# One transfer a term for the codes of a round, routing moved in chunk 0, and other moves in the front of a token-mixing and expert kernel

## The chip, the cores and the metric

The kernel runs on one core of a Trainium2 chip. The metric is device microseconds of one execution. The engines are named as in the profile: PE (TensorE, its weight loads apart as PEld), DVE (VectorE), ACT (ScalarE), POOL (GpSimd) and SP (SyncE, which here only issues transfers). Times within the profiled execution are microseconds from the start of its span.

## What is computed

4 sequences of 1024 tokens with 256 channels, all in float32. The input is normalised, then goes through two branches whose outputs are added to it: an RWKV-6 mixer (attention side) and a layer of 8 experts of which each token takes one.

```python
xn = layernorm(x)
# attention side
b_a = shift(xn) - xn
h   = tanh((xn + b_a * miu_x) @ A)          # 5 terms of rank 32: the "codes"
miu = einsum(h, Bp) + lam                   # 5 terms of 256
w_in, k_in, v_in, r_in, g_in = xn + b_a * miu
w = td_miu + tanh(w_in @ tdA) @ tdB
k = k_in @ Wk.T * exp(min(w, 0)); v = v_in @ Wv.T; r = r_in @ Wr.T
g = tanh(g_in @ Wg1) @ Wg2
y = wkv6(r, k, v, w, u)                     # recurrence along the tokens, 4 heads of 64
att = (groupnorm(y) * gamma + beta) * g @ Wo.T
# expert side
p = softmax(xn @ Wr + br); e = argmax(p)
ffn = (relu(xn @ W1[e] + b1[e]) @ W2[e] + b2[e]) * p[e]
out = x + att + ffn
```

## The kernel before

**Front.** The 4096 tokens are taken in 8 rounds `j` of 512 (4 tiles of 128). In a round DVE takes the statistics (`moments`, line 685), POOL the power -1/2 of the variances (`inverse_deviation`), DVE and ACT write the normalised rows (`normalise`), PE transposes them, ACT copies them out (`columns`), DVE adds the shifted rows (`shifted`), PE makes the codes and the router's logits (`ln_codes`, `ln_logits`), and ACT and DVE split the codes into a high and a low term (`codes`, `low_codes`), each of 128 partitions (4 tiles of 32 rows) by 640. Each term has two buffers, taken by turns, so a buffer is written anew only when the transfer that keeps its contents has landed: ACT waits for `ch0` or `ch1`, DVE for `cl0` or `cl1`.

**Codes through DRAM.** SP copies the normalised rows of a round to DRAM (`xkr`, line 1536, 512 KB) and then keeps the codes (`keep_codes`, line 1482): four transfers of 32 partitions for the high term (`cdh_d`) and four for the low term (`cdl_d`), 80 KB each. The high term of the last round is kept from ACT's queue. When all that a unit needs has landed, `codes(u, c)` (line 1491) reads it back, four transfers, into the tile `cd`, from which PE makes the mixtures (`mixed`). `codes(0, 0)` needs rounds 0 to 6 and the even buffers, `codes(1, 0)` round 7 as well. On SP's queue follow the 16 loads of the experts' weights `w1` and `w2`, 512 KB each, then `codes(0, 1)`.

**Chunks.** The sequences are cut in 8 chunks of 128 tokens and in 2 units `u` of two sequences. In chunk 0 the mixtures, key, value, receptance and gate of unit 0 are made with nothing else running, and DVE does the routing in between: `probabilities`, `totals_of_tiles`, `tiles_of_experts`, `places`, `slots`, `places_of_tiles`; PE counts the tokens of each expert (`counts`) and ACT copies the counts out (`counted`). POOL then scatters the tokens' rows and probabilities to their slots in `tile_d` in DRAM, 32 indirect transfers (line 1455) with `difference(0, 1)` after number 18, reads the result back to `of_row`, and DVE makes the rows of the expert tiles from it (`rows_of_tiles`). The levels (`level`, lines 882 and 889, and `grow`) build the decayed products within a chunk.

**Halves.** From there the work goes in 14 halves `h`, each with one unit and chunk, the levels of the other unit, and up to three of the 39 expert tiles (`tokens`, `hidden`, `down` on PE). `EACH` says how many: none in half 0, two in halves 4, 7, 10 and 13, three elsewhere. A half with two tiles leaves out the first of its three places. The order on each engine is written out by hand, and each engine works strictly in that order; waits are on semaphores.

Of the kernel before, what the change touches and what calls it, by code (L numbers as in the profile page):

```python
# [6 lines left out]
F32 = mybir.dt.float32  # L7
# [17 lines left out]
LORA, NS = 32, 5  # L25
# [14 lines left out]
EACH = [0 if h == 0 else 2 if h > 3 and h % 3 == 1 else 3 for h in range(NU - 2)]  # L40
# [28 lines left out]
CSN, CRN = 64, 64  # L69
# [17 lines left out]
def program(nc, io):  # L87
    with ExitStack() as ctx:
# [78 lines left out]
        cdh_d = nc.dram_tensor("cdh_d", [LORA, CODES], F32, kind="Internal").ap()  # L167
        cdl_d = nc.dram_tensor("cdl_d", [LORA, CODES], F32, kind="Internal").ap()
# [72 lines left out]
        def kept(d, j, t):  # L241
            return d[:, TC5 * (4 * j + t):TC5 * (4 * j + t + 1)]
# [38 lines left out]
        def tensor_program(pe):  # L281
# [334 lines left out]
            counts()  # L616
# [4 lines left out]
            mixed(0, 0, 3)  # L621
            pe.wait_ge(s["wvc"], 1)
# [60 lines left out]
        def vector_program(dve):  # L683
# [78 lines left out]
            def probabilities():  # L762
                dve.wait_ge(s["exp"], 1)
                step(6, dve.tensor_reduce(m1, ex, AX.X, ALU.add))
                dve.reciprocal(m1, m1).then_inc(s["step"])
                dve.wait_ge(s["step"], 7)
                dve.tensor_tensor(ex, ex, bcast(m1, E), ALU.mult).then_inc(s["ve"])
                dve.wait_ge(s["ve"], NJ + 1)
                dve.tensor_reduce(prob[:, :], ex, AX.X, ALU.max).then_inc(s["ve"])
                dve.wait_ge(s["ve"], NJ + 2)  # L770
                dve.tensor_tensor(oh, ex, bcast(prob[:, :], E), ALU.is_equal).then_inc(s["ve"])
                dve.wait_ge(s["ve"], NJ + 3)
                dve.wait_ge(s["c2"], 80)
                dve.tensor_tensor(oh, oh, rank8, ALU.mult).then_inc(s["ve"])
                dve.wait_ge(s["ve"], NJ + 4)
                dve.tensor_reduce(m1, oh, AX.X, ALU.max).then_inc(s["ve"])
                dve.wait_ge(s["ve"], NJ + 5)
                dve.tensor_tensor(oh, rank8, bcast(m1, E), ALU.is_equal).then_inc(s["step"])
# [192 lines left out]
            def half(h):  # L971
# [24 lines left out]
                if fb is not None:  # L996
                    expert_out(fb)
                if h == 0:
                    rows_of_tiles()
                affine(u, c)  # L1000
                levels(*v, 5)
# [11 lines left out]
            for j in range(NJ):  # L1013
                normalise(j)
                if j:
                    shifted(j - 1)
                if j + 1 < NJ:
                    moments(j + 1)
                if j > 1:
                    low_codes(j - 2)  # L1020
                if j == 2:
                    weights()
                elif j == 4:
                    centred()
# [11 lines left out]
            totals_of_tiles()  # L1036
            mixed(0, 0, 2)
            added(0, 0, 2)
            tiles_of_experts()
            key(0, 0)  # L1040
            mixed(0, 0, 3)
            added(0, 0, 3)
            places()
            slots()
            places_of_tiles()
            mixed(0, 0, 4)
# [47 lines left out]
        def scalar_program(act):  # L1094
# [221 lines left out]
            for t in range(4):  # L1316
                act.dma_start(kept(cdh_d, j, t), codes_h[j % 2][LORA * t:LORA * (t + 1), :]).then_inc(s[f"ch{j % 2}"], 16)
# [3 lines left out]
            counted()  # L1321
            decay_down(0, 0)
            decay(0, 0)
            bonus(0, 0)
            act.wait_ge(s["bst"], 1)
# [40 lines left out]
        def gpsimd_program(pool):  # L1366
# [48 lines left out]
            def half(h):  # L1415
# [10 lines left out]
                deviation(u, c)  # L1426
                if h == 0:
                    tokens(0)
                    tokens(1)
# [4 lines left out]
                if c + 1 + u < NCH:  # L1434
                    difference(1 - u, c + 1 + u)
                if fc is not None:
                    expert_rows(fc)
# [16 lines left out]
            for t in range(NT):  # L1454
                pool.indirect_dma_start(tile_d, bass.IndirectOffsetOnAxis(entry[:, t:t + 1], 0), kept_of[:, t, :], None).then_inc(s["kept"], 16)  # L1455
                if t == 18:
                    difference(0, 1)
            pool.wait_ge(s["kept"], 16 * NT)
# [19 lines left out]
        def sync_program(sp):  # L1478
# [3 lines left out]
            def keep_codes(j):  # L1482
                if j < NJ - 1:
                    sp.wait_ge(s["hi"], j + 1)
                    for t in range(4):
                        sp.dma_start(kept(cdh_d, j, t), codes_h[j % 2][LORA * t:LORA * (t + 1), :]).then_inc(s[f"ch{j % 2}"], 16)
                sp.wait_ge(s["lo"], j + 1)
                for t in range(4):
                    sp.dma_start(kept(cdl_d, j, t), codes_l[j % 2][LORA * t:LORA * (t + 1), :]).then_inc(s[f"cl{j % 2}"], 16)

            def codes(u, c):
# [3 lines left out]
                for k in range(4):  # L1495
                    src = (cdl_d if k % 2 else cdh_d).rearrange("r (s b t) -> r s b t", s=NS, b=NB)
                    sp.dma_start(cd[LORA * k:LORA * (k + 1), u, :, :].rearrange("r s (b n) -> r s b n", b=UB),
# [35 lines left out]
            for j in range(NJ):  # L1533
                sp.wait_ge(s["xna"], j + 1)
                sp.wait_ge(s["xnd"], j + 1)
                sp.dma_start(xkr[j, :, :, :], xtok[:, 4 * j:4 * j + 4, :]).then_inc(s["xk"], 16)
                keep_codes(j)

                if j > 5:
                    u = j - 6  # L1540
# [84 lines left out]
```

## Time and profile before

| | us |
|---|---|
| median of 3 runs | 694.54 (694.14 to 694.78) |
| the profiled execution | 696.46 |
| its span | 695.1 |
| PE busy | 595.3 (86%) |
| DVE busy | 430.3 (62%) |
| ACT busy | 274.5 (39%) |
| POOL busy | 222.4 (32%) |

The span is what the profile covers of its execution; the remaining 1.4 us lie around it. Busy shares are means over stages that are limited by different things: the front up to 75 us, chunk 0 up to about 192 us, the halves, and the tail.

### The profile page before, as it was taken

To read this page: it belongs to the slowest core of one execution; us is meant where nothing else is said; L and a number is where in the kernel's file an instruction comes from. 1 tells how busy PE (TensorE), PEld (TensorE's weight loads), DVE (VectorE), ACT (ScalarE), POOL (GpSimd) and SP (SyncE) were. 2 spreads that over 40 slices of the span, in tenths; PEclk is the share of its full clock that TensorE was granted. 3 is DMA by queue.
4 is the path that set the end of the run, shared out by engine and by line. 5 is a ranking of instruction groups with operands and counts; after the bars stand their busy time and mean duration, and the time that the engine had idled before them with its cause. 6 is when DMAs were issued, how large, how long until landed. Compare 5 with 4: busy or idle time off the path is not lost.

```text
span 695.1 us, 20016 instructions
## 1 busy us (share of the span) xinstructions
PE 595.3 (86%) x7986; PEld 498.2 (72%) x7986; DVE 430.3 (62%) x1091; ACT 274.5 (39%) x580; POOL 222.4 (32%) x178
## 2 busy tenths in 40 slices
PE   2995551648799999989999989999989999989785
PEld 2884340537588888878888878888778888877674
DVE  5884450634767676766767676767666667676432
ACT  3773110021245454525353525353525353525331
POOL 3130046071323333323333323333313333322413
PEclk9998585676899999999999999999989999999988
DMA  9977793180222333322323322333222333121322
GB/s 279 261 200 216 215 366 68 44 252 3 63 46 63 55 70 62 63 40 62 63 62 63 62 40 63 62 63 63 62 40 62 63 63 62 24 40 25 62 32 31
DMA packets 62989, 61.48 MB, mean 88 GB/s; under 512 B 7345, under 2 KB 57266, under 8 KB 62754
## 3 DMA queue, kind: packets, MB, share of 16 engines
q1 hardware_dynamic: 48834, 44.99, 23.7%
q0 software_dynamic: 12896, 14.50, 14.5%
q8 instruction: 65, 1.06, 0.7%
q10 hardware_dynamic: 1168, 0.71, 0.4%
q14 instruction: 26, 0.21, 0.1%
HBM read 41.36 MB, written 23.14 MB: 93 GB/s over the span
## 4 chain that ended last, share of the span: by engine, by line
PE 70%; issue 9%; DVE 7%; POOL 4%; DMA 4%; another core or an unknown queue 3%; SPq 2%; ACT 1%; DVEq 0%; ACTq 0%; POOLq 0%
PE F L552 10%; PE F L544 10%; PE LL L433 9%; PE G L372 8%; PE YB L521 4%; PE G L388 4%; PE YB L477 3%; PE G L342 3%; PE YB L475 3%; PE YB L502 2%; PE G L403 2%; PE YB L506 2%; DVE mix L854 2%; POOL tile_d L1455 2%
## 5 line engine op out<-in xcount | busy, mean ns | idle before, releaser
L1407 POOL DMA_INDIRECT out<-ys,dst_row x39 | 65.4, 1676 | 197.6 <-DVE ys L969 158.1
L889 DVE COPY_PREDICATED AP_<-msk,LL 128x256 f32<-128x256 uint32 x96 | 51.2, 533 | 56.9 <-PE LL L433 32.0
L433 PEld LDWEIGHTS LL<-R,K 64*64 64x64 f32 x3072 | 56.8, 140 | 35.3 <-issue 21.5
L854 DVE SCALAR_TENSOR_TENSOR mix<-G,vec,ba 128x256 f32<-128x256 f32 x160 | 69.6, 477 | 17.1 <-issue 9.2
L433 PE MATMUL LL<-R,K 64*64 64x32 f32 x3072 | 67.5, 227 | 14.7 <-DVE D L907 8.9
L544 PEld LDWEIGHTS F<-xsT,w1s 128*128 128x128 f32 x624 | 73.7, 192 | 6.5 <-issue 5.4
L544 PE MATMUL F<-xsT,w1s 128*128 128x128 f32 x624 | 78.1, 278 | 0.0
L552 PE MATMUL F<-w,hsT 128*128 x312 | 77.2, 391 | 0.8 <-ACT hsT L1254 0.8
L342 PE MATMUL G<-cd,bst 128*128 128x256 f32 x160 | 41.7, 350 | 40.2 <-issue 23.0
L1254 ACT ACTIVATE hsT<-F,b1c 128x128 f32<-128x128 f32 x156 | 44.8, 372 | 62.7 <-PE F L544 62.7
L552 PEld LDWEIGHTS F<-w,hsT 128*128 128x128 f32 x312 | 58.3, 193 | 9.1 <-issue 1.4
L905 DVE TENSOR_TENSOR R<-R,D 128x256 f32<-128x256 f32 x112 | 48.6, 434 | 23.9 <-issue 19.3
L1393 POOL DMA_INDIRECT xs<-xn_d,src_row x39 | 44.6, 1143 | 51.8 <-PE F L533 41.2
L342 PEld LDWEIGHTS G<-cd,bst 128*128 128x128 f32 x160 | 26.3, 199 | 44.9 <-issue 23.6
L862 DVE TENSOR_TENSOR mix<-mix,xnT 128x512 f32<-128x512 f32 x80 | 55.2, 690 | 2.0
L1385 POOL TENSOR_TENSOR gn<-gn,small 128x8 f32<-128x8 f32 x16 | 26.9, 1680 | 69.8 <-DVE gn L942 69.7
L969 DVE SCALAR_TENSOR_TENSOR ys<-F,of_row,b2t 128x256 f32<-128x256 f32 x39 | 18.9, 484 | 47.9 <-PE F L552 46.9
L906 DVE TENSOR_TENSOR K<-K,D 128x256 f32<-128x256 f32 x112 | 46.6, 416 | 0.0
L1247 ACT ACTIVATE w1s<-w 128x1024 f32 x39 | 41.8, 1072 | 3.2 <-issue 2.9
L1236 ACT ACTIVATE xsT<-F 128x256 f32<-128x256 f32 x39 | 15.0, 384 | 67.8 <-PE F L533 67.8
L1381 POOL TENSOR_TENSOR ba<-xnT 128x512 f32<-128x512 f32 x16 | 17.8, 1115 | 63.9 <-DVE mix L854 63.6
L477 PE MATMUL YB<-V,AT 128*128 128x64 f32 x256 | 38.0, 274 | 0.0
(148 smaller groups left out, 1109.3 us busy)
## 6 DMA issues: line engine op xcount, KB each, us to landing
w<-in_W SPq DMA_DIRECT2D x16, 512.0 KB, 7.6
cd<-cdh_d SPq DMA_DIRECT2D x32, 160.0 KB
cd<-cdl_d SPq DMA_DIRECT2D x32, 160.0 KB
b2t<-in_b SPq DMA_DIRECT2D x39, 128.0 KB
w<-in_x SPq DMA_DIRECT2D x8, 512.0 KB, 9.3
xn_d<-w SPq DMA_DIRECT2D x8, 512.0 KB
out<-in_x SPq DMA_DIRECT2D x8, 512.0 KB
out<-res POOLq DMA_DIRECT2D x16, 256.0 KB, 4.5
```

The lines of the kernel that those rows point to most:

```text
L342: i1 = pe.matmul(bk[:, cc * UN:(cc + 1) * UN], bst[:, n, cc * P:(cc + 1) * P], cd[:, u, n, :].bitcast(F32R), start=True, stop=True)
L372: i1 = pe.matmul(bank(u, c, name)[:, co * UN:(co + 1) * UN], w[:, cc, co * P:(co + 1) * P], mixed_in(u, c, n, cc), start=(cc == 0), stop=( ...
L433: i1 = pe.matmul(pairs[at, (h * CC + cc) * UB + b, 0:LEAF if li == 0 else LEAF // 2], keys[rows, cc, b, at], now, start=True, stop=True, t ...
L477: i1 = pe.matmul(Y[:, at + HEAD * h:at + HEAD * (h + 1)], AT[:, u, h, cc, b, :], V[:, u, b, cc * P + h * HEAD:cc * P + (h + 1) * HEAD], st ...
L544: i1 = pe.matmul(FB[:, k * P:(k + 1) * P], w1s[:, cc, k, :], xsT[:, cc, :], start=(cc == 0), stop=(cc == 1))
L552: i1 = pe.matmul(FB[:, 0:C], hsT[:, k, :], w2[:, bass.ds(number[f] * (HC * C) + k * C, C)], start=(k == 0), stop=(k == HC - 1))
L854: i1 = dve.scalar_tensor_tensor(mixed_in(u, c, n, cc), bk[:, cc * UN:(cc + 1) * UN], cvec(LAM + CC * n, cc), ba[:, cc, :, :].rearrange("p ...
L862: dve.tensor_tensor(buf, buf, xunit(u, c, 1), ALU.add).then_inc(s["x"])
L889: dve.copy_predicated(to, m, pairs[:, :, 0:LEAF // 2].rearrange("p g (n t) -> p g n t", t=B)).then_inc(s["a"])
L905: dve.tensor_tensor(r2, r2, bcast(tt[:, :, 0], B), ALU.mult)
L906: dve.tensor_tensor(k2, k2, bcast(tt[:, :, 1], B), ALU.mult)
L1407: pool.indirect_dma_start(io["out"], bass.IndirectOffsetOnAxis(dst_row[:, f:f + 1], 0), ys[:, f % 2, :], None, compute_op=ALU.add).then_in ...
```

## The change

Five edits, made together:

- The two DRAM tensors of the codes become one, `cd_d`, with the low term's rows below the high term's. A term of a round is kept by one transfer of 128 partitions, and `codes` reads back with two transfers of 64 partitions instead of four of 32. On SP the codes of round `j - 1` are kept after the row copy of round `j`.
- `moments(j + 1)` comes ahead of `normalise(j)` on DVE.
- In chunk 0 `counts` and `counted` come later, the last six steps of `probabilities` (as `largest`) go behind `mixed(0, 0, 2)`, `totals_of_tiles` and `tiles_of_experts` go behind `added(0, 0, 3)`, and `places`, `slots` and `places_of_tiles` behind `mixed(0, 0, 4)`.
- The power of the first group norm, `deviation(0, 0)`, goes from half 0 to behind scatter 28; the gathers `tokens(0)` and `tokens(1)` go behind `difference(1, 1)`, and `rows_of_tiles` behind level 5 of half 0.
- `EACH` gives two tiles to half 1 and three to half 4.

```diff
-EACH = [0 if h == 0 else 2 if h > 3 and h % 3 == 1 else 3 for h in range(NU - 2)]
+EACH = [0 if h == 0 else 2 if h % 3 == 1 and h != 4 else 3 for h in range(NU - 2)]
...
-CSN, CRN = 64, 64
+CSN, CRN = 16, 32
...
-        cdh_d = nc.dram_tensor("cdh_d", [LORA, CODES], F32, kind="Internal").ap()
-        cdl_d = nc.dram_tensor("cdl_d", [LORA, CODES], F32, kind="Internal").ap()
+        cd_d = nc.dram_tensor("cd_d", [2 * LORA, CODES], F32, kind="Internal").ap()
...
-        def kept(d, j, t):
-            return d[:, TC5 * (4 * j + t):TC5 * (4 * j + t + 1)]
+        def kept(term, j):
+
+            return cd_d[LORA * term:LORA * (term + 1), 4 * TC5 * j:4 * TC5 * (j + 1)].rearrange("r (t n) -> t r n", n=TC5)
...
             mixed(0, 0, 1)
-            counts()
             decay_down(0, 0)
             mixed(0, 0, 2)
             decay_up(0, 0)
             key(0, 0)
             mixed(0, 0, 3)
+            counts()
...
+
+            def largest():
                 dve.wait_ge(s["step"], 7)
...
-                if h == 0:
-                    rows_of_tiles()
-                affine(u, c)
-                levels(*v, 5)
+                affine(u, c)
+                levels(*v, 5)
+                if h == 0:
+                    rows_of_tiles()
...
-            for j in range(NJ):
-                normalise(j)
-                if j:
-                    shifted(j - 1)
+            normalise(0)
+            moments(1)
+            for j in range(1, NJ):
+                if j == 1:
+                    normalise(1)
                 if j + 1 < NJ:
                     moments(j + 1)
+                if j > 1:
+                    normalise(j)
+                shifted(j - 1)
...
             added(0, 0, 1)
-            totals_of_tiles()
             mixed(0, 0, 2)
+            largest()
             added(0, 0, 2)
-            tiles_of_experts()
             key(0, 0)
             mixed(0, 0, 3)
             added(0, 0, 3)
+            totals_of_tiles()
+            tiles_of_experts()
+            mixed(0, 0, 4)
             places()
             slots()
             places_of_tiles()
-            mixed(0, 0, 4)
             added(0, 0, 4)
...
-            for t in range(4):
-                act.dma_start(kept(cdh_d, j, t), codes_h[j % 2][LORA * t:LORA * (t + 1), :]).then_inc(s[f"ch{j % 2}"], 16)
+            act.dma_start(kept(0, j), codes_h[j % 2]).then_inc(s[f"ch{j % 2}"], 16)
...
-                deviation(u, c)
-                if h == 0:
-                    tokens(0)
-                    tokens(1)
+                if h:
+                    deviation(u, c)
...
                     difference(1 - u, c + 1 + u)
+                if h == 0:
+                    tokens(0)
+                    tokens(1)
...
                 if t == 18:
                     difference(0, 1)
+                elif t == 28:
+                    deviation(0, 0)
...
-                    for t in range(4):
-                        sp.dma_start(kept(cdh_d, j, t), codes_h[j % 2][LORA * t:LORA * (t + 1), :]).then_inc(s[f"ch{j % 2}"], 16)
+                    sp.dma_start(kept(0, j), codes_h[j % 2]).then_inc(s[f"ch{j % 2}"], 16)
                 sp.wait_ge(s["lo"], j + 1)
-                for t in range(4):
-                    sp.dma_start(kept(cdl_d, j, t), codes_l[j % 2][LORA * t:LORA * (t + 1), :]).then_inc(s[f"cl{j % 2}"], 16)
+                sp.dma_start(kept(1, j), codes_l[j % 2]).then_inc(s[f"cl{j % 2}"], 16)
...
-                for k in range(4):
-                    src = (cdl_d if k % 2 else cdh_d).rearrange("r (s b t) -> r s b t", s=NS, b=NB)
-                    sp.dma_start(cd[LORA * k:LORA * (k + 1), u, :, :].rearrange("r s (b n) -> r s b n", b=UB),
+                src = cd_d.rearrange("r (s b t) -> r s b t", s=NS, b=NB)
+                for k in range(2):
+                    sp.dma_start(cd[2 * LORA * k:2 * LORA * (k + 1), u, :, :].rearrange("r s (b n) -> r s b n", b=UB),
                                  src[:, :, UB * u:UB * (u + 1), c * P:(c + 1) * P]).then_inc(s[f"cr{u}"], 16)
...
-            for j in range(NJ):
-                sp.wait_ge(s["xna"], j + 1)
-                sp.wait_ge(s["xnd"], j + 1)
-                sp.dma_start(xkr[j, :, :, :], xtok[:, 4 * j:4 * j + 4, :]).then_inc(s["xk"], 16)
-                keep_codes(j)
-
-                if j > 5:
-                    u = j - 6
+            for j in range(NJ + 1):
+                if j < NJ:
+                    sp.wait_ge(s["xna"], j + 1)
+                    sp.wait_ge(s["xnd"], j + 1)
+                    sp.dma_start(xkr[j, :, :, :], xtok[:, 4 * j:4 * j + 4, :]).then_inc(s["xk"], 16)
+                if j:
+                    keep_codes(j - 1)
+
+                if j > 6:
+                    u = j - 7
```

## Rows read from the trace of the kernel before

**Rows 1.** The page: span, then PE, DMA share and GB/s in forty slices
```profile
span 695.1 us, 20016 instructions
...
PE   2995551648799999989999989999989999989785
...
DMA  9977793180222333322323322333222333121322
GB/s 279 261 200 216 215 366 68 44 252 3 63 46 63 55 70 62 63 40 62 63 62 63 62 40 63 62 63 63 62 40 62 63 63 62 24 40 25 62 32 31
```
**Rows 2.** Chain of waits, whole span: start, us, what
```profile
60.83 14.47 issue
...
104.15 18.80 another core or an unknown queue
...
272.63 1.78 PE G L372 x8
...
306.10 1.78 PE G L372 x8
...
340.79 1.78 PE G L372 x8
```
**Rows 3.** Timeline, SP's queue: start, us, engine, line, out<-in, how many
```profile
27.13 0.37 SPq L1536 DMA_DIRECT2D xn_d<-w  x1
...
27.55 2.58 SPq L1486 DMA_DIRECT2D cdh_d<-cd  x4
...
66.20 2.02 SPq L1489 DMA_DIRECT2D cdl_d<-cd  x4
...
69.62 0.67 SPq L1497 DMA_DIRECT2D cd<-cdh_d  x1
...
71.68 0.63 SPq L1497 DMA_DIRECT2D cd<-cdl_d  x1
```
**Rows 4.** Timeline of the front: ACT, PE, DVE; in brackets the idle time before
```profile
34.22 0.74 ACT L1121 ACTIVATE cd<-R 128x640 fp32r<-128x640 f32 x1 [0.83 <-DMA cdh_d<-cd]
...
46.85 2.39 PE L312 MATMUL YB<-D,tg 128*32 128x128 f32 x80
...
52.35 2.39 PE L312 MATMUL YB<-D,tg 128*32 128x128 f32 x80
...
59.13 0.82 DVE L718 TENSOR_TENSOR cd<-R,cd 128x640 fp32r<-128x640 f32 x1 [2.85 <-DMA cdl_d<-cd]
```
**Rows 5.** DMA issues: count, KB each, median us from issue to landing
```profile
cdl_d<-cd SPq DMA_DIRECT2D x32, 80.0 KB, 2.1
...
of_row<-tile_d POOLq DMA_DIRECT2D x1, 39.0 KB, 2.2
```
**Rows 6.** DMA queues from 66.4 to 69.4: packets, MB, share of 16 engines
```profile
q1 hardware_dynamic: 315, 0.52, 57.6%
q10 hardware_dynamic: 90, 0.15, 14.4%
```
**Rows 7.** Timeline of chunk 0, DVE: routing, and the first level
```profile
79.33 1.10 DVE L783 TENSOR_TENSOR_SCAN res<-res 128x32 f32<-128x32 f32 x8
...
81.98 0.42 DVE L790 TENSOR_TENSOR w1s<-res,AT 128x256 f32<-128x256 f32 x1
...
83.30 0.17 DVE L794 TENSOR_SCALAR small<-small 128x8 f32<-128x8 f32 x1
...
95.02 0.74 DVE L882 COPY_PREDICATED AP_<-msk,LL 128x512 f32<-128x512 uint32 x1 [0.30 <-PE LL L433]
```
**Rows 8.** Timeline: last scatter, read back, power of half 0, rows of tiles
```profile
156.43 1.07 POOL L1455 DMA_INDIRECT tile_d<-kept_of,entry  x1 [0.30 <-issue]
...
158.92 0.59 POOL L1459 DMA_DIRECT2D of_row<-tile_d  x1 [1.43 <-DMA tile_d<-kept_of,entry]
...
176.63 1.68 POOL L1385 TENSOR_TENSOR gn<-gn,small 128x8 f32<-128x8 f32 x1 [16.14 <-DVE gn L942]
...
180.82 0.18 DVE L821 CAST src_row<-of_row 128x39 int32<-128x39 f32 x1
```

More of the change, by code:

```diff
@@ L1320, in scalar_program @@
             act.wait_ge(s["w"], 256)
-            counted()
             decay_down(0, 0)
@@ L1324, in scalar_program @@
             bonus(0, 0)
+            counted()
             act.wait_ge(s["bst"], 1)
```

## The prediction, made before the change was run

> **What bounds the kernel now.** I read the page first: the span and the forty slices [rows 1]. From slice 11 on (counted from 0, 17.4 us each) PE is busy 9 tenths or more almost everywhere, and the fourteen halves there are paced by PE. Slices 3 to 10, some 140 us, are the part in which PE stands still for long, and every edit but one lies in them. So I read the chain of waits next [rows 2]. It has two long stretches without PE before 160 us: 14.47 us from 60.83, between PE's last round of the front and the first `mixed` of chunk 0 at 75.30, and 18.80 us from 104.15, while GpSimd sends the first 19 of its 32 scatters.
>
> Whose the first stretch is, the timeline of SP's queue shows [rows 3]. SP issues the first row copy (`xkr`) only at 27.13, when its loads are out, and then needs 2.58 us for the four `cdh_d` transfers of a round and about as much for the four `cdl_d`. With the row copy that is more than 5 us of issuing a round, and it never catches up: the last four of round 6 go out from 66.20 to 68.22, the four reads of `codes(0, 0)` from 69.62 to 72.30, and PE starts at 75.30. PE had made the codes of round 6 by 54.74 [rows 4]. The rows of ACT and DVE there show the same lag further back: they wait for a keep to land before they may overwrite a code buffer, 0.83 us early and 2.85 us late in the front. So what ends last before chunk 0 is the chain code made, code kept, code read back.
>
> **One transfer a term.** Eight issues of a round become two. SP's issuing falls from about 5.4 us to about 1.3 us a round, and SP is no longer what the codes wait for. (The keep of a round now stands on SP behind the row copy of the next, whose rows are written well before; that costs nothing.) What is late next is the transfer itself. Before, each of the four carried 80 KB [rows 5], 32 partitions to 32 rows of DRAM, the same count outermost on both sides. The new one carries 320 KB, and its sides differ: 128 partitions in SBUF, and in DRAM a view `t r n` whose outermost count is 4. No transfer in the trace of before has such a pair, so its cost is bounded from both sides. Either it is cut over all 16 engines like its predecessors (20 KB an engine), or only into the 4 parts that both outermost counts can be divided by, 80 KB on each of 4 engines with 12 standing by. The rows don't decide between the two. I take the second, because the only price that the trace has for a keep at full width was paid by a shape with 32 outermost on both sides, the new shape has just that feature changed, and a cut by whole outermost blocks is the simple way to share it out. The Trainium skill ("DMA: Bandwidth & Descriptors", Why a DMA increments its semaphore by 16 and not by 1) says outright that the number of engines is the largest up to 16 that divides the slowest count of both patterns, which gives 4 here; no run shown so far tests it. By its other advice, to coalesce small transfers into one large one (Rules for kernel authors), the sum would be that of the first rival.
>
> The price of 80 KB on one engine: in slice 5 all 16 are 9 tenths busy or more and move 366 GB/s [rows 1], 22.9 GB/s each, so 81,920 B take 3.6 us. The nearest window in which keeps dominate gives a slower figure [rows 6]: 57.6% and 14.4% of 16 engines over 3 us are 34.6 engine-us for 0.67 MB, so 4.2 us. The quick end is 3.2 us (25.6 GB/s; an estimate, a tenth above the slice). I take 3.6, since the four engines would be kept full as in slice 5, and keep both ends. A row copy of 512 KB stays on 16 engines: 32 KB each, 1.4 us.
>
> Now the queue of those four engines. The first keep had landed by 34.2 [rows 4]; I let keeps begin at 33.5, behind the loads and the first two row copies. Before `codes(0, 0)` they must pass the 14 keeps of rounds 0 to 6, six more row copies, and the high term of round 7, which ACT issues in the meantime: 33.5 + 15 x 3.6 + 6 x 1.4 = 95.9. A round then costs these engines 2 x 3.6 + 1.4 = 8.6 us, above the 5.5 us that lie between PE's codes of one round and of the next, 46.85 and 52.35 [rows 4], so they set the front's pace: ACT stands at `ch`, DVE at `cl`, and behind ACT's wait stand `columns` and so PE's codes, behind DVE's `shifted` and `moments`. From the end of the last keep's issue (68.22) to PE's first `mixed` (75.30) were 7.1 us, 2.7 of them four read issues, of which two remain: 5.5 without the last transfer itself. First `mixed` at 101.4 instead of 75.30: **+26.1 us** (by 3.2 us a keep +20, by 4.2 us +35). The reads themselves have 64 partitions outermost on both sides and stay wide. The bulk loads of `w1` and `w2` and `codes(1, 0)` follow on SP at the same distance as before, so what comes after moves along.
>
> **Statistics one round ahead.** It takes DVE's wait for GpSimd's power off the path of a round. With the keeps at 8.6 us a round it is worth nothing; with quick keeps PE's own 5.5 us leave it 0 to 2 us in all.
>
> **Routing spread.** `counts` and `largest` go to places where PE and DVE stood waiting, and `counted` on ACT has at most 0.3 us of `value` behind it; `totals_of_tiles` (1.10 us) leaves the place ahead of `mixed(0, 0, 2)`, which I let start 0.5 us sooner, about half of that. But `totals_of_tiles` and `tiles_of_experts` (from 81.98 to 83.47, 1.5 us) now lie between `added(0, 0, 3)` and `mixed(0, 0, 4)` [rows 7], where DVE was already the one waited for, until the first level at 95.02. So +1.1 + 1.5 - 0.5 = **+2.1 us** (0 to +3).
>
> **Power between two scatters.** After scatter 28 GpSimd waits for `gv`, and the last three scatters queue behind that wait. Before, they had gone out by 157.5 and the power ran at 176.63 at once, so it gains nothing there. Now, counted from the power's start T: power 1.68, three scatters about 1.37 apart (1.07 and a gap of 0.30), 2.49 from the last one's start to `of_row` [rows 8] and 2.2 for that to land [rows 5]: rows are back at T + 9.3. DVE came to `rows_of_tiles` at T + 4.2 (180.82); it now stands behind `affine` and level 5, some 2.6 us more by the same trace, and DVE would stand there with `added`, `gated` and level 6 behind it: **+2.5 us** (0 to +4). Against it, three scatters less fall into the stretch before `gv`, in which PE, DVE and ACT stand still for much of the time: three times 1.37 at most; I take **-2** (-4 to 0). The 18.80 us of standstill [rows 2] stay: the same 19 scatters go out in a row, against much the same work. What makes the engines stand there the trace doesn't tell, so the range takes in 4 us either way for it.
>
> **A tile moved from half 1 to half 4.** Key to key across a half with two tiles takes 33.47 us, across one with three 34.69 [rows 2]: -1.2 in one half and +1.2 in the other, 0. In half 1 POOL's `tokens(2)` then waits for PE's `tokens(0)` with the power of the half queued behind it, as in every half with two tiles, so that is in the 33.47.
>
> **Sum.** 26.1 + 2.1 + 2.5 - 2 = +28.7. The profiled execution took 696.46 us against the median of 694.54; the sum is made within the profiled execution, and its difference is put on the median: 694.5 + 28.7 = **723**.
>
> **The rivals.** First, the other side: the new transfers run on all 16 engines. Then 320 KB take 0.9 us of each engine, the front goes at PE's pace, and the last keep follows from PE's codes of round 6: 54.74, two ACT steps of 0.7, DVE 0.82, issue 0.65 and 2.1 to landing [rows 4, 5] make 59.7; the reads then take 4.3 us to PE's start, 64. That is -11.3 before chunk 0, and with +2.6 for the rest 694.5 - 8.7 = **686**, down to 682 if the rounds shorten too. It decides from the point where a keep takes less than about 2 us of its busiest engine, for then two keeps and a row copy fit into PE's 5.5 us. For it speaks that SP's issuing is so plainly the limit now; against it the one unlike feature of the transfer, its 4 outermost blocks. I give it 0.15. Second: four engines, but the keeps are half hidden, because the runs of 2560 B flow faster when 12 engines are silent, at 2.6 us a keep: first `mixed` at 86, **705 to 708**; the rows of DRAM writes show nothing so quick: 0.05. Third, the scatters' standstill grows or shrinks by much more than 4 us, since `level` 1 now meets the scatters later: **708 or 738**, which the forecast's own range holds already.
>
> **How the numbers follow.** Forecast 0.80 (723, own range 709 to 738 by 3.2 and 4.2 us a keep with the bounds of the rest), wide rival 0.15, half-hidden 0.05. The range 704 to 740 leaves out the first rival and little else. About 0.2%, 1.4 us, is what a measurement of this kernel can tell from no change. Faster 0.15, same 0.01, slower 0.84.
>
> **What would show it.** In the profile after, the keeps should be `cd_d<-cd` of 320 KB with 5 us or more to landing, while the DMA row shows some 3 tenths through slices 2 to 5; ACT and DVE should wait for that DMA in each round, and rounds should be 8 to 9 us apart. Keeps that land within 3 us and a first `mixed` before 66 would prove the forecast wrong. DVE's `rows_of_tiles` should wait for `of_row` by 2 to 3 us, the first level should lie 22 us behind the first `mixed` (19.7 before), and key to key should be 33.5 us across half 1 and 34.7 across half 4. If the halves from 2 on changed otherwise, the reading of them as PE's own would be wrong.

## The result and the profile after

The changed kernel takes 725.94 us (median of 10 runs, 720.71 to 732.03), the kernel before 693.83 us beside it: a ratio of 1.0458, 95% interval 1.0419 to 1.0498. That is 31.4 us above the 694.54 us shown ahead of the prediction; forecast were +28.7. The profiled execution has a span of 726.1 us, 31.0 above [rows 1]. The profiled execution of the kernel before, 696.46 us, is up to 5.1 us longer than the medians of its runs (691.35 to 694.54 beside the kernels of this document), so comparisons of spans with it make a kernel look quicker than the times do.

The page of the changed kernel: span, PE, granted clock, DMA share and GB/s in forty slices (18.2 us each).

```profile
span 726.1 us, 19937 instructions
...
PE   3977116326958999999999999999989999989875
...
PEclk9987557558688999999999999999999999989989
DMA  9944329807221333323333331524142343121322
GB/s 280 266 139 135 110 69 331 208 0 248 37 62 16 66 54 67 60 60 60 60 59 66 55 74 24 82 41 89 38 78 61 54 72 54 29 31 31 54 35 30
```

Against [rows 1], the DMA row (the busy share of 16 engines) falls to 2 to 4 tenths in slices 2 to 5, where it was 7 to 9, and the bulk of the loads (331 GB/s) lies a slice later. The chain of waits (start, us, what) shows what came in its place:

```profile
31.04 12.82 DMA cd_d<-cd
...
49.94 15.60 DMA cd_d<-cd
...
74.54 29.92 issue
...
127.31 7.90 another core or an unknown queue
...
137.73 16.05 another core or an unknown queue
...
207.47 3.55 DMA tile_d<-kept_of,entry
211.30 2.43 DMA of_row<-tile_d
```

The keeps themselves now stand on the path, and PE's standstill before chunk 0 has grown from 14.47 to 29.92 us [rows 2]. SP's queue in the front and the waits between 20 and 105 us (in all, times, longest):

```profile
62.18 1.93 SPq L1544 DMA_DIRECT2D xn_d<-w  x1
64.16 3.38 SPq L1494 DMA_DIRECT2D cd_d<-cd  x1
67.58 3.17 SPq L1496 DMA_DIRECT2D cd_d<-cd  x1
70.86 2.39 SPq L1544 DMA_DIRECT2D xn_d<-w  x1
...
98.77 1.37 SPq L1504 DMA_DIRECT2D cd<-cd_d  x2
```
```profile
DVE cd L718 <- DMA cd_d<-cd: 31.4, 6, 8.2
...
ACT cd L1128 <- DMA cd_d<-cd: 18.2, 5, 6.6
```

From one row copy to the next are 8.68 us, and one issue now holds SP for over 3 us. DVE waits up to 8.2 us for a keep; before, its waits were the 2.85 us of [rows 4] and one of 4.0. The DMA view from 40 to 60 us, in slices of half a microsecond, gives the rate between the row copies:

```profile
DMA  9776432222222235899964432322232345899843
GB/s 270 138 187 133 87 98 102 102 97 102 97 86 101 94 83 129 199 288 254 250 152 131 149 107 101 111 102 102 92 129 97 77 96 135 215 268 281 216 118 115
```

Two tenths of busy time (0.25 to 0.29 of 16 engines where no row copy runs) and 102 GB/s are four engines at 25.5 GB/s; 327,680 B then take 3.2 us. The same view from 40 to 100 us, in slices of 1.5 us, shows how the queue runs empty:

```profile
DMA  8422278422377332486222387322222222100000
GB/s 199 106 101 95 93 205 218 129 105 108 90 206 205 102 100 98 142 207 181 96 93 84 110 206 191 114 97 97 87 83 83 84 87 89 67 26 27 26 22 0
```

SP's last keep ahead of the reads is issued by 79.63, the reads go out at 98.77. Up to 92 us four engines are busy; from 93 to 98 the busy share is 0.07 of 16 and the rate 26 GB/s, which is a single engine. So in the last 6 us ahead of the reads a single engine is still behind the other three. The kernel with the one transfer alone shows the same (27 GB/s from 96 to 100); why that engine is late, no view shows.

The 31.0 us, stretch by stretch, each from the first instruction named to the next in the two timelines:

| stretch | before | after | difference |
|---|---|---|---|
| start to first `mixed` (PE) | 75.30 | 104.45 | +29.15 |
| to the first scatter (GpSimd) | 20.51 | 21.86 | +1.35 |
| to the `difference` behind 19 scatters | 43.57 | 43.62 | +0.05 |
| to the power of half 0 | 37.25 | 33.07 | -4.18 |
| to the output projection of half 0 (PE, L521) | 13.77 | 16.96 | +3.19 |
| to the end | 504.7 | 506.14 | +1.44 |

The lines of before that the table rests on, beside the 75.30 and 176.63 of [rows 2] and [rows 8], from GpSimd's timeline and from the chain:

```profile
95.81 1.19 POOL L1455 DMA_INDIRECT tile_d<-kept_of,entry  x1 [0.19 <-issue]
...
139.38 1.54 POOL L1381 TENSOR_TENSOR ba<-xnT 128x512 f32<-128x512 f32 x1 [19.48 <-DVE mix L854]
```
```profile
190.40 1.93 PE YB L521 x8
```

Those of the changed kernel, from the timelines of GpSimd, DVE and PE and from the chain:

```profile
126.31 1.37 POOL L1462 DMA_INDIRECT tile_d<-kept_of,entry  x1 [2.97 <-DVE entry L818]
...
169.93 1.54 POOL L1387 TENSOR_TENSOR ba<-xnT 128x512 f32<-128x512 f32 x1 [19.32 <-DVE mix L856]
...
203.00 1.67 POOL L1391 TENSOR_TENSOR gn<-gn,small 128x8 f32<-128x8 f32 x1 [18.75 <-DVE gn L944]
...
211.30 0.59 POOL L1468 DMA_DIRECT2D of_row<-tile_d  x1 [2.48 <-DMA tile_d<-kept_of,entry]
```
```profile
126.53 0.73 DVE L884 COPY_PREDICATED AP_<-msk,LL 128x512 f32<-128x512 uint32 x1
...
213.75 0.18 DVE L823 CAST src_row<-of_row 128x39 int32<-128x39 f32 x1 [3.23 <-DMA of_row<-tile_d]
```
```profile
104.45 1.19 PE L342 MATMUL G<-cd,bst 128*128 128x256 f32 x4 [29.92 <-issue]
...
215.59 1.11 PE L514 MATMUL YB<-con,z 128*128 128x128 f32 x4 [4.25 <-DVE z L964]
216.49 1.91 PE L403 MATMUL G<-mix,wg 128*128 128x256 f32 x4
```
```profile
219.96 1.92 PE YB L521 x8
```

In the four kernels of this document that have the front of before (before itself, and the tile, routing and power alone) the first `mixed` lies between 72.45 and 75.30. So a difference of 3 us there is no evidence by itself; the +29.15 is.

### The profile page after: what moved, and what is told of

Its sections match the earlier page's. It is cut to its first block, busy times and chain, and to the rows that moved or that the text cites. A ratio compares the mean times of both kernels' runs of the same rounds, so it can differ in the third digit from the quotient of the medians.

```text
span 726.1 us, 19937 instructions
## 1 busy us (share of the span) xinstructions
PE 600.7 (83%) x7986; PEld 504.6 (69%) x7986; DVE 428.9 (59%) x1091; ACT 274.1 (38%) x580; POOL 220.8 (30%) x178
## 4 chain that ended last, share of the span: by engine, by line
PE 69%; issue 7%; DMA 7%; DVE 7%; SPq 5%; another core or an unknown queue 3%; POOL 2%; ACT 0%; DVEq 0%; ACTq 0%; POOLq 0%
PE F L552 9%; PE F L544 9%; PE LL L433 9%; PE G L372 8%; PE YB L521 4%; DMA cd_d<-cd 4%; PE YB L477 4%; PE G L342 3%; PE YB L475 3%; PE G L388 3%; DVE mix L856 2%; PE G L403 2%; PE YB L502 2%; PE YB L506 2%
## 5 line engine op out<-in xcount | busy, mean ns | idle before, releaser
L1399 POOL DMA_INDIRECT xs<-xn_d,src_row x39 | 43.8, 1122 | 45.7 <-PE F L533 37.4
```

## The experiments

Theory: a keep whose DRAM view has 4 outermost blocks runs on 4 engines, and that is nearly all of the loss. Rivals: the size of the transfer, the order on SP, or the edits inside chunk 0. "First mixed" is the time in the trace at which PE starts chunk 0, "landing" the median time from a keep's issue to its end, and a ratio is that of the time to the time of before in runs beside it, with its 95% interval. In the cuts of code `...` stands for what is left out.

### The shape of the keep

**Four keeps a term, all else as changed.**

```
-  sp.dma_start(kept(0, j), codes_h[j % 2]) ...
+  for t in range(4):
+      sp.dma_start(kept(0, j, t), codes_h[j % 2][LORA*t:LORA*(t+1), :]) ...
...
```

> The changed kernel, but each term of a round is kept by four transfers of 32 partitions again (80 KB, 32 outermost on both sides); the two reads and all the other edits stay. If the one transfer with 4 outermost blocks is what costs, and the rest of the change is worth the +2.6 us of the prediction: SP issues 5.4 us a round again, first mixed at 75 to 77 us, keeps land in about 2 us, the time is 692 to 698. If the cost lies in the moved keep (behind the next round's row copy), in the statistics one round ahead or in the routing, the first mixed stays beyond 90 and the time is above 715.

First mixed at 73.72, landing 2.1 us, 694.95 us: 1.0056 of before (1.0018 to 1.0093), +3.9 us where +2.6 was forecast for the rest. The loss of the front is gone with this edit.

**One transfer a term alone, on the kernel before.**

```
-  for t in range(4):
-      sp.dma_start(kept(cdh_d, j, t), codes_h[j % 2][LORA*t:LORA*(t+1), :]) ...
+  sp.dma_start(kept(cdh_d, j), codes_h[j % 2]) ...   # view "r (t n) -> t r n"
...
```

> The kernel before with one edit only: each term of a round is kept by one transfer of 320 KB, in DRAM the view t r n (4 outermost). The order of SP, the reads and everything else are those of before. Four-engine theory: a keep takes 3.6 us or more of its engines, 8 to 9 us a round, first mixed at 101 to 105 us, 720 to 725. If the transfer alone is harmless and other edits of the change cost the time: first mixed below 80 and 683 to 700.

First mixed at 106.14 (1.1 us beyond the range expected), 725.27 us, 1.0497 of before (1.0427 to 1.0566). The single edit is enough.

**The same transfer with 128 rows outermost.**

```
-  return cd_d[LORA*term:LORA*(term+1), 4*TC5*j:4*TC5*(j+1)].rearrange("r (t n) -> t r n", n=TC5)
+  return cd_d[4*LORA*term:4*LORA*(term+1), TC5*j:TC5*(j+1)]
...
```

> The changed kernel, still one transfer of 320 KB a term and two reads of 64 rows, with runs of 2560 B as before, but the DRAM rows are laid out so that the outermost count is 128 on both sides of a keep. The reads fetch other codes than the mixture wants, of the same shape and amount, so the mixtures hold other values; that is the only part left wrong. If the 4 outermost blocks bind the transfer to 4 engines: now all 16 share it, a keep lands in about 2 to 2.5 us, DVE and ACT wait no longer for keeps, first mixed at 63 to 67 us, 681 to 688. If one transfer of 320 KB, or two keeps a round through one queue, is slow by itself: first mixed stays at 95 to 105 and the time at 715 to 727.

Same bytes, runs and issues, yet first mixed at 69.17, 35 us earlier than in the changed kernel, and neither ACT nor DVE waits for a keep any more. So neither size nor the order on SP is the cause. It misses the 67 in two places: PE's codes of round 6 started at 54.25, 1.9 us behind those of before [rows 4], and the reads, issued from 61.87 while the keeps of round 7 were under way, took 7.3 us to PE's start. The landing, 4.2 us over all 15 keeps and 2.6 for the 8 issued from 40 to 60 us, missed the 2 to 2.5 expected. The DMA view from 40 to 60 us, and the keeps of SP's timeline:

```profile
DMA  9972110009899999100099999960079999992097
GB/s 352 354 254 90 51 45 2 0 0 369 287 325 354 325 353 321 51 25 0 0 379 396 317 335 334 332 223 23 25 281 368 333 384 339 346 318 53 0 353 277
```

```profile
53.84 0.32 SPq L1494 DMA_DIRECT2D cd_d<-cd  x1
54.70 0.32 SPq L1496 DMA_DIRECT2D cd_d<-cd  x1
```

While bytes are moved the DMA row mostly shows 9 tenths and 320 to 390 GB/s, so all engines are at work; the issue that took 3.2 us takes 0.32. The time, however, is 691.28 us, 1.0012 of before (0.9970 to 1.0054), not the 681 to 688 expected. Where the 6 us gained at the front went, the traces don't show: this kernel's span is 5.0 us below that of before, much as its front is, and that profiled execution of before is 5.1 us above the median of its runs here. In which stretch those runs are quicker is not known.

**Two blocks outermost.**

```
-  sp.dma_start(kept(0, j), codes_h[j % 2]) ...
+  for g in range(2):
+      sp.dma_start(kept(0, j, g), codes_h[j % 2][2*LORA*g:2*LORA*(g+1), :]) ...
...
```

> The changed kernel, but each term of a round is kept by two transfers of 64 partitions (160 KB each, in DRAM the same view with 2 outermost instead of 4). If the outermost count sets the number of engines, each of these runs on 2 engines, 80 KB an engine, and if both use the same two, these carry 160 KB a term: 7.2 us a term, first mixed at about 33.5 + 15 x 7.2 + 6 x 1.4 + 5.5 = 155 us and a time near 775; if they use different engines, first mixed at 100 to 106 as in the changed kernel. If the size of a transfer were the cause, half the size could not be slower: 104 or less.

765.19 us (a single run), first mixed at 144.21. The DMA view from 40 to 60 us:

```profile
DMA  1111111101111111111111118993211211111111
GB/s 51 51 51 36 41 51 51 51 26 36 51 51 47 48 49 53 51 51 51 51 51 51 56 51 287 338 328 115 94 63 51 84 51 56 51 51 51 51 51 51
```

Half the size is twice as slow: 51 GB/s, two engines at 25.5, and the two transfers of a term use the same two. At that rate a term takes 6.4 us, and 33.5 + 15 x 6.4 + 6 x 1.4 + 5.5 = 143.4, the 144.21 measured; the 155 expected had the price of 7.2. Two outermost blocks, two engines; four, four; 128, all. That is the rule of the Trainium skill cited in the prediction ("DMA: Bandwidth & Descriptors", Why a DMA increments its semaphore by 16 and not by 1), and these runs agree with it.

**A layout that is wide and can be read.** Chunk m and row r of 128 numbers lie at 128 x (32 m + 5 r); the stride from one partition to the next is then 640 throughout, as four times 32 rows by 5 x 128 are just the 20 chunks of a round.

```
+  return bass.AP(cd_d.tensor, (term*(CODES//P + 8) + 4*NS*j)*LORA*P, [[TC5, P], [LORA*P, NS], [1, P]])
...
```

> The changed kernel with one transfer of 320 KB a term and 128 outermost on both sides, in a layout from which the codes can be read rightly: chunk m and row r of 128 numbers lie at 128 x (32 m + 5 r), so a keep writes runs of 512 B instead of 2560 B, and a half is read by eight transfers instead of two (four more issues than before ahead of the first mixed, 2.6 us). Four-engine theory: the keeps spread over 16 engines, land within 4 us, first mixed at 65 to 70 us, 684 to 692, faster than both kernels. If size or queue is what costs, or runs of 512 B cost more than 3 us a keep: first mixed at 90 or more, above 710.

First mixed at 67.35, a keep lands in 3.4 us, 691.07 us, 0.9984 of before (0.9956 to 1.0013). The front came as expected; the time is inside the 684 to 692, but it isn't shown to be faster than before: 8 us earlier at the first `mixed`, 1 us in the end (-3.0 to +0.9). Its span, too, is 6.1 us below that of before.

### The other edits, each alone on the kernel before

**The slanted keeps alone.**

```
-  sp.dma_start(kept(cdh_d, j, t), codes_h[j % 2][LORA*t:LORA*(t+1), :]) ...   # four a term
+  sp.dma_start(kept(0, j), codes_h[j % 2]) ...   # kept() as above
...
```

> The kernel before with one edit only: one transfer of 320 KB a term with 128 outermost on both sides, in the slanted layout (runs of 512 B, eight reads a half). Statistics, routing, power and tiles are those of before. If the edits inside chunk 0 cost the 3.9 us by which the kernel with four keeps came out slower than before, and add to the front's gain: 691.1 - 3.9, 687 or 4 us below before, with the first mixed at 67 to 69 us. If they cost nothing on a quick front: the same as the slanted kernel with all edits, 1 us below before.

688.59 us against 693.08, 0.9897 (0.9829 to 0.9964), with the first mixed at 66.45. So some of the other edits probably cost what the front gains; the two intervals overlap a little.

**The tile of half 1 in half 4.**

```
-  2 if h > 3 and h % 3 == 1 else 3
+  2 if h % 3 == 1 and h != 4 else 3
```

> The kernel before with one edit only: the tile of half 1 moved to half 4. By the prediction 0 us (-1.2 in half 1, +1.2 in half 4). Rival: in half 1 the 1.2 us were hidden behind the chain of chunk 0, and half 4 pays: +1.2 us.

0.9988 (0.9950 to 1.0027): the time can't tell 0 from +1.2. The traces show more, from one output projection to the next: half 4 takes 34.69 us here and 34.68 in the changed kernel, 33.48 before; but half 1, which lost the tile, takes 34.88 and 33.42, against 33.17 before. The granted clock shows what happened in half 1. Before, 460 matmuls keep PE busy for 33.08 of the 33.17 us at a clock of 1.00; without the tile 434 matmuls take 31.20 us at 0.95 in the changed kernel and 32.78 us at 0.90 here. In the changed kernel PE has gaps in the first 10 us of that half, and behind them it stays for 4 us near the lower of its two levels, 1.2 GHz (0.52 from 229.89, 0.62 from 231.89). At 1.00 half 1 would take some 31.6 us, an estimate: 33.08 less 3.66 (PE's busy time in later halves with three and two tiles, 34.69 and 31.03) plus 2.2 of gaps. So the tile's time was gained, and the clock took it back.

**Routing alone** (`counts`, `counted` and `largest` moved as well).

```
-  totals_of_tiles()
   mixed(0, 0, 2)
+  largest()
   added(0, 0, 2)
-  tiles_of_experts()
   key(0, 0)
   mixed(0, 0, 3)
   added(0, 0, 3)
+  totals_of_tiles()
+  tiles_of_experts()
+  mixed(0, 0, 4)
...
-  mixed(0, 0, 4)
...
```

> The kernel before with one edit only: counts, counted, largest, the totals and the tiles of experts at their new places in the front of chunk 0. By the prediction +2.1 us (0 to +3), and the first level comes 22 us behind the first mixed instead of 19.7. Rival: DVE has slack there and the first level moves, but the standstill behind the scatters takes it up: 0.

1.0005 (0.9979 to 1.0031). The first level came 21.8 us behind the first mixed and the first scatter 21.55 instead of 20.51; from there to GpSimd's next `difference` are 0.3 us less, so 0.7 of the 1.04 us come through. The time lies with the rival's 0, but its interval, -1.5 to +2.1 us, doesn't exclude the +2.1.

**Power between the scatters alone** (with `rows_of_tiles` and the first gathers moved as in the change).

```
   if t == 18:
       difference(0, 1)
+  elif t == 28:
+      deviation(0, 0)
...
```

> The kernel before with one edit only: GpSimd's power of half 0 between scatters 28 and 29, rows_of_tiles behind level 5, and the first two gathers behind the difference of half 1. By the prediction +0.5 us (-4 to +4): +2.5 as DVE waits for the rows, -2 as three scatters leave the stretch ahead of gv. Rival: the scatters left behind make DVE and the gathers late and the gain ahead of gv is nothing: +2.5 or more.

0.9953 (0.9917 to 0.9988), -3.2 us. In its GpSimd timeline the stretch from `difference` to power shrinks from 37.25 to 35.87, and from power to output projection it grows from 13.77 to 14.57:

```profile
133.21 1.54 POOL L1381 TENSOR_TENSOR ba<-xnT 128x512 f32<-128x512 f32 x1 [15.93 <-DVE mix L854]
...
169.08 1.67 POOL L1385 TENSOR_TENSOR gn<-gn,small 128x8 f32<-128x8 f32 x1 [21.76 <-DVE gn L942]
```

Of the 8.5 us by which its span is shorter, 6.3 lie ahead of all that was edited: 2.9 in the front, 3.4 from the 19th scatter to `difference`, 16.89 us instead of 20.44. That stretch differs between the traces of kernels that have the same text in chunk 0 up to there (18.8 with one transfer alone, 22.1 with slanted keeps alone), so it can't be put down to the edit.

**Slanted keeps and power together** (both edits above).

```
+  sp.dma_start(kept(0, j), codes_h[j % 2]) ...
...
+  elif t == 28:
+      deviation(0, 0)
...
```

> The kernel before with two edits: the slanted keeps (one transfer a term over 16 engines, eight reads a half), and GpSimd's power between scatters 28 and 29 with what belongs to it. If the gains of the two kernels that had them alone add up (4.5 and 2.6 to 3.2 us by medians and ratio): 7 to 8 us below before, 685 to 687. If the power's gain was chance: 4 to 5 us below before.

684.39 us against 693.31, 0.9883 (0.9824 to 0.9941): -8.1 us (-12.2 to -4.1), what was expected if the two gains add. That they add isn't shown by the times: by the ratio the slanted keeps alone are at -7.1 (-11.9 to -2.5). The trace shows the power's part: from `difference` to the power 34.09 us instead of 37.16 with slanted keeps alone, and from the power to the output projection 14.24 instead of 13.95.

**And the statistics one round ahead.**

```
-  normalise(j); shifted(j - 1); moments(j + 1)
+  moments(j + 1); normalise(j); shifted(j - 1)   # for j > 1; the calls of a round in order
...
+  keep_codes(j - 1)   # on SP, behind the row copy of round j
...
```

> The kernel with slanted keeps and the moved power, and with the statistics one round further in front as well (with the changed order of row copies and keeps on SP). By the prediction 0 to -2 us against the kernel without them, now that the keeps are quick. Rival: the order in which a keep waits behind the row copy of the next round makes the last keep later: +1 us or more, first mixed at 67.4 instead of 66.5.

690.54 us, 0.9954 (0.9911 to 0.9996), while the first mixed stays where it was (68.14 and 68.28). Neither mechanism holds: the front gains nothing, and the time is some 5 us above the kernel without the edit, by intervals that overlap. In its trace the loss lies behind the front: the standstill behind the scatters is 22.79 us instead of 20.28, power to output projection 16.72 instead of 14.24, and from there to the end 505.61 instead of 501.24, 3.2 of it in one more half at a lower clock. Whether an order of the front can bring that about, or two single traces just differ so much, stays open.

**Rows of tiles one place later**, on the kernel with slanted keeps and power.

```
-  if h == 0:
-      rows_of_tiles()
   added(u, c + 1, 4)
   gated(u, c)
+  if h == 0:
+      rows_of_tiles()
```

> The kernel with slanted keeps and the moved power, and rows_of_tiles one place further back, behind added and gated of half 0 (1.4 us of DVE). There DVE stood 2.07 us for of_row while PE waited for z, 4.25 us in the changed kernel, with PE at half clock right behind it. If that stand is what the moved power costs: DVE waits 0.7 us or less for of_row, PE no longer waits over 1 us for z, from the power to PE's next output projection 13 us or less (14.24 without the edit, 16.96 in the changed kernel), 1.5 to 2 us less than the kernel without it: some 683 to 685, 8 to 10 us below before. Rival: the gathers that wait for the rows become late in turn, and PE stands at its first tile instead: the same time as without the edit, or 1 us more.

682.11 us against 692.86, 0.9845 (0.9797 to 0.9894), 10.7 us below before: the lowest median of all, but its interval overlaps with that of the kernel without the edit. In its timelines PE waits 0.44 us for z (1.54 without the edit, 4.25 in the changed kernel), though DVE still stands 1.84 us for the rows (2.07 without the edit; 0.7 or less was expected), and PE another 1.87 for the level behind them:

```profile
169.71 0.66 PE L513 MATMUL YB<-con,z 128*128 128x128 f32 x4 [0.44 <-DVE z L961]
170.20 1.03 PE L402 MATMUL G<-mix,wg 128*128 128x256 f32 x4
```
```profile
171.49 0.50 DVE L820 CAST src_row<-of_row 128x39 int32<-128x39 f32 x1 [1.84 <-DMA of_row<-tile_d]
```

Power to output projection is 13.17 us, 1.07 less than without the edit, just short of the 13 expected. Its span is only 0.9 us below that of the kernel without the edit: from the 19th scatter to `difference` it had 17.17 us (20.28), the varying standstill, and from the output projection to the end 506.86 (501.24), with the clock lowered in three halves instead of one. So this one trace shows 1 us in the stretch that the edit is meant for, and no more.

## Why the prediction came out right, step by step

- **Four engines.** Right, and it is the whole loss: with one transfer alone the time rose by 34 us, with 128 outermost the front came 35 us earlier. The rival of 16 engines saw the direction and was too quick: with its two reads the first mixed came at 69.17, not 64 (67.35 with the eight reads of the slanted keeps), as the reads took 7.3 us to PE's start instead of 4.3, and the time with all edits is 691 rather than 686.
- **The price of a keep.** Mis-sized, and other errors cancel it. On four engines alone it is 3.2 us, the quick end, not 3.6: the 366 GB/s of slice 5 were shared out over 16 full engines, though the row only says 9 tenths or more; over nine tenths of 16 they are 25.4 GB/s each. With 3.2 the sum puts the first mixed at 95.4; it came at 104.45, inside the bounds of +20 to +35. The other 9 us are terms that the sum has not. The round came out at the forecast 8.6 (8.68 us, which less two keeps of 3.2 leaves 2.3 for the row copy instead of 1.4), and the reads went out at 98.77 (forecast 95.9), the last 6 us of it on a single engine, while the sum shares all bytes evenly among four. Both may have the same cause, an engine slower than the other three, as the 1.4 fits with two engines; that stays open. PE began 5.7 us later (5.5). So the mechanism was right, and that 101.4 lies within 3 us of 104.45 is in part luck.
- **SP's issuing.** Wrong. It was to fall to 1.3 us a round; it rose to some 8.5 us (1.93 + 3.38 + 3.17). A keep's issue took 0.94 us in the first round and 0.55 at 100.19, when the engines had run empty, and over 3 us between. When the last one ahead of the reads was out, at 79.63, 0.92 MB of SP's transfers were still to be moved, nearly three keeps. So an issue stands while earlier transfers drain, and SP goes at the pace of the four engines. The sum isn't touched by it, because the reads wait for the last keep to land and not for SP.
- **Statistics.** Forecast at 0 with slow keeps. First mixed is 104.45 with all edits and 106.14 with the transfer alone, a difference from which nothing can be read (two reads more, another order on SP, and up to 3 us between traces of the same front). Behind quick keeps it was to bring 0 to 2 us; the front gained nothing, and the time was some 5 us higher, for reasons that stay open.
- **Routing.** The size at the level was right (22.1 us behind the first mixed, forecast 22), the term too large: of the +2.1 in the sum 1.35 us reached the first scatter and 1.40 the `difference` behind it. Alone it is 1.04 and 0.70 there, and the time changes by 0.3 us, within its interval of -1.5 to +2.1.
- **Power.** Both halves came, larger: -4.18 for the forecast -2, +3.19 for +2.5; DVE waits 3.23 us for `of_row`, 10.75 us behind the power's start (forecast 9.3). The net is -1.0 in the trace, forecast +0.5. The first half is the moved power's own: in the kernels that have it the stretch takes 32.6 to 35.9 us, in the others 36.7 to 37.4. The second half is not its own alone: power to output projection takes 14.57 with the power alone and 14.24 with slanted keeps and power (13.7 to 14.0 without), but 16.6 to 17.3 in every kernel that has the statistics edit as well. What adds the other 2.5 us is not shown.
- **The tile moved.** Half 4 pays its 1.20 us as said. Half 1 has the length forecast, 33.42 against 33.5, by luck: it was 33.17 before, and the 1.5 us that the missing tile saves by the estimate above went to a granted clock of 0.95 instead of 1.00, which the sum doesn't know. Term 0, measured +1.44 to the end; of falls of the clock in later halves both traces have one of some 3.2 us (half 10 before, half 13 after), so these cancel.
- **Standstill.** 20.29 us behind the 19th scatter, 20.44 before: it stayed, as forecast, and what causes it was not found. In the other traces it lies between 16.9 and 22.8 us, so the 4 us either way were a fair bound.

The sum by the measured terms: 29.15 + 1.40 - 0.99 + 1.44 = 31.0. That a measurement can tell 1.4 us from no change was too hopeful: the intervals here are 2 to 5 us either way.

## What to carry to other kernels

When several transfers are merged into one, look at the outermost count on both sides: a view that puts 4 blocks in front of 32 rows uses 4 engines, while the same bytes with 128 rows outermost use all. Where the layout in DRAM is free, choose its strides such that the partitions follow each other by one stride. And check a sum that came out right stretch by stretch: here a keep's price, the drain at the end and the clock of a half were each off, and the errors in part cancelled. An effect of a few microseconds is read from several runs beside each other, as single traces of this kernel differ by as much where their text is the same.

## What the runs showed of the hardware

**An issue can take as long as a transfer.** The same keep held SP for 0.32 us with all engines, once the front's first rounds with their 1.0 to 1.3 us were over, and for 3.2 us with four, while earlier transfers were still to be moved.

**The granted clock fell in some halves with two tiles.** A later half with three tiles keeps PE busy throughout (34.69 of 34.69 us at 1.00 from 598.02 in the changed kernel). A half with two takes 33.47 us at 1.00; in most profiles one of these, in two profiles two, takes 35.1 to 36.7, and which one differs: half 10 before, half 13 in the changed kernel, half 7 with one transfer alone. Two halves of the changed kernel, 10 and 13 (window, length, busy time of PE, weight loads, DVE, ACT and GpSimd, then the granted clock):

```profile
529.87:563.34 33.47, 31.03 (x439) 25.91 (x439) 23.22 (x58) 13.48 (x29) 9.88 (x7) 1.00 0.29 54
632.71:669.36 36.65, 34.21 (x439) 28.67 (x439) 23.31 (x58) 13.47 (x29) 8.71 (x6) 0.91 0.18 31
```

The same 439 matmuls take 3.2 us more, at a granted clock of 0.91 (the third number from the end): for a part of the window PE was at the lower of its two levels, 1.2 GHz. PE had gaps of 2.4 us in all in either, at the same places, and in half 13 the clock fell behind them (0.57, 0.50, 0.50 and 0.72 in windows of 2 us from 642.71, with PE busy for nearly all of them). What decides between the two is not shown. Behind PE's wait of 4.25 us for z the lower level is seen closer:

```profile
204.00:215.50 11.50, 4.22 (x117) 2.84 (x116) 6.90 (x20) 1.39 (x3) 7.60 (x8) 0.89 0.34 62
215.50:220.00 4.50, 4.41 (x41) 3.35 (x41) 1.11 (x5) 1.03 (x2) 0.96 (x1) 0.53 0.20 58
```

At 0.53, near 1.2 GHz, the four matmuls of L403 took 1.91 us; in the kernel with the rows one place later, where PE had waited 0.44 us, they took 1.03. The wait just ahead doesn't decide it: the kernel before shows 1.91 there too (from 187.45) with no wait for z, the kernel with the tile alone 1.92 behind 0.44 us, and the one with slanted keeps and power 1.03 behind 1.54 us.
